# First layer's edge stage written out, with gathers by pair of sub-blocks and ring places read from a table

**Profiler page.** How to read it: one execution, slowest core, us unless ns; L and a number is a source line. 1 busy time by engine, 2 the same in 40 slices (tenths; PEclk the granted TensorE clock), 3 DMA queues, 4 the chain that set the end, 5 groups by cost and what they waited for, 6 DMA issues and landing times. The chain is left out here.

```text
span 4968.0 us, 73144 instructions
## 1 busy us (share of the span) xinstructions
PE 3615.9 (73%) x18686; PEld 2853.6 (57%) x18687; DVE 2782.5 (56%) x7241; ACT 2018.2 (41%) x6637; POOL 2051.4 (41%) x2092
## 2 busy tenths in 40 slices
PE   6677777795999457778778678776736555667995
PEld 3455555585888346666555566665624433456885
DVE  4477677646122456676566677765746665772112
ACT  0466666421222137667733567665310100121221
POOL 0566666000222025666611466663066666202221
PEclk9788878896999769999988799998857776878997
DMA  2566666353777656676633667664344443204556
GB/s 78 179 183 185 185 184 181 91 154 103 259 267 279 231 212 223 209 226 205 179 118 142 203 214 241 209 180 141 108 159 147 145 128 101 91 27 160 186 180 221
DMA packets 353503, 858.98 MB, mean 173 GB/s; under 512 B 52389, under 2 KB 162828, under 8 KB 344588
## 3 DMA queue, kind: packets, MB, share of 16 engines
q0 software_dynamic: 144384, 455.22, 30.4%
q1 hardware_dynamic: 208780, 399.80, 24.0%
HBM read 770.02 MB, written 84.81 MB: 172 GB/s over the span
## 5 line engine op out<-in xcount | busy, mean ns | idle before, releaser
L1867 POOL DMA_INDIRECT h<-h_table,src_of x944 | 923.2, 978 | 1028.8 <-PE ps L1905 504.0
L1881 PE MATMUL ps<-h,gat_layer_hot 128*128 128x261 f32 (+1 forms) x3136 | 875.8, 427 | 326.4 <-DVE h L2119 100.5
L1881 PEld LDWEIGHTS ps<-h,gat_layer_hot 128*128 128x128 f32 x3136 | 622.0, 209 | 492.7 <-issue 253.7
L2141 DVE TENSOR_TENSOR acc<-acc,ps 128x522 f32 (+1 forms) x696 | 420.1, 604 | 375.4 <-PE ps L1881 229.4
L745 POOL DMA_INDIRECT edges_rows<-kv_table,src_of x464 | 465.3, 1003 | 396.2 <-DVE edges_out_rows L844 141.5
L1970 ACT ACTIVATE h<-h,gat_shared 128x128 f32<-128x128 f32 x1872 | 582.7, 399 | 8.7 <-issue 6.4
L1867 POOL DMA_INDIRECT x<-h_table,src_of x448 | 434.4, 970 | 216.9 <-issue 109.8
L1881 PE MATMUL ps<-x,gat_layer_hot 128*128 128x261 f32 (+1 forms) x1504 | 422.6, 430 | 138.2 <-DVE x L2119 57.2
L1032 ACT ACTIVATE acc<-ps,moe_experts_b 128x256 f32<-128x256 f32 (+1 forms) x512 | 201.3, 444 | 612.5 <-PE ps L982 580.0
L1881 PEld LDWEIGHTS ps<-x,gat_layer_hot 128*128 128x128 f32 x1504 | 300.3, 210 | 216.0 <-DVE gat_layer_hot L2114 88.4
L982 PE MATMUL ps<-moe_experts_turned,moe_experts_w 128*128 128x256 f32 (+1 forms) x2048 | 402.6, 355 | 2.4 <-DMA moe_experts_w<-in_L_ffn_W 2.4
(11 more groups left out here) (379 smaller groups left out, 5951.1 us busy)
## 6 DMA issues: line engine op xcount, KB each, us to landing
moe_experts_w<-in_L_ffn_W SPq DMA_DIRECT2D x128, 1024.0 KB
gat_layer_hots<-hot_table SPq DMA_DIRECT2D x174, 562.0 KB
hot_table<-acc SPq DMA_DIRECT2D x58, 562.0 KB
h<-h_table,src_of POOLq DMA_INDIRECT x944
edges_dst_row<-dst_rows SPq DMA_DIRECT2D x58, 256.0 KB
acc<-src_rows SPq DMA_DIRECT2D x58, 256.0 KB
acc<-dst_rows SPq DMA_DIRECT2D x58, 256.0 KB
h_table<-h SPq DMA_DIRECT2D x10, 1280.0 KB
```

The lines of the kernel that those rows point to most:

```text
L1867: nc.gpsimd.indirect_dma_start(g.rows(t, e, 0, W), None, g.table, bass.IndirectOffsetOnAxis(ap=k.src_of[:, 2 * t + e:2 * t + e + 1], axis= ...
L1881: mm = nc.tensor.matmul(k.ps[t % S * PIECES + p][:, 0:PIECE], hot[:, t % HOTS, e, :], g.rows(t, e, p * PIECE, (p + 1) * PIECE), start=(e = ...
L2141: v.tensor_tensor(acc, acc, k.psum[:, t % S * PIECES:t % S * PIECES + PIECES, 0:PIECE], ALU.add).then_inc(added, 1)
```

**Old kernel.**

| | us |
|---|---|
| time, median of 3 | 4961.1 (4956.29 to 4968.75) |
| profiled execution | 4969.84 |
| its span in the trace | 4968.0 |
| first gather of the edge stage (L745) | starts at 143.5 |
| last gather of the edge stage (L745) | starts at 886.0 |
| 464 gathers of the stage, busy on GpSimd | 465.3 |
| busy over the whole span: TensorE / VectorE / ScalarE / GpSimd | 3615.9 / 2782.5 / 2018.2 / 2051.4 |

**Task.**

```python
q = (feat @ Wq.T + bq).reshape(n, H, HD)          # H = 8 heads, HD = 32
k = (feat @ Wk.T + bk).reshape(n, H, HD)
v = (feat @ Wv.T + bv).reshape(n, H, HD)
score = jnp.einsum('ehd,ehd->eh', q[edge_dst], k[edge_src])
score = jnp.clip(score / math.sqrt(HD), -10.0, 10.0)
...
ex = jnp.exp(score - smax[edge_dst])
den = jax.ops.segment_sum(ex, edge_dst, num_segments=n)
alpha = ex / den[edge_dst]
wv = jax.ops.segment_sum(alpha[:, :, None] * v[edge_src], edge_dst, num_segments=n).reshape(n, C)
y = wv @ Wp.T + bp
x = feat + y
...                                                # then feed-forward, experts, three further attention layers
```

**Change tried.** The first layer's edge stage is written out for all 232 items on all engines, instead of a loop over 12. GpSimd gathers each of the 208 pairs once (416 indirect DMAs where there were 464); two items that share a pair read the same place. So VectorE reads, for each item, the ring place and the number of pairs that must have landed from small tables into registers. SyncE waits for each pair's landing and passes it on as one count (`landed`), and waits until the last item of a pair has been weighed, then tells GpSimd (`freed`). The loads of destination rows move from SyncE to ScalarE. The products have three buffers in place of two. The preparation phase makes the tables.

```diff
-            ringed(dve, ITEMS, RING, [multiply, reduce, clip, None, weigh, None, None, add])
+            written(ITEMS, [multiply, reduce, clip, None, weigh, None, None, add])
...
+def written(n, steps):
+    depth = len(steps) - 1
+    for r in range(-depth, n):
+        for j, step in enumerate(steps):
+            if step and 0 <= r + depth - j < n:
+                step(r + depth - j)
...
+            for j in range(PAIRS):                                  # SyncE
+                sp.wait_ge(gathered[j % RING], (j // RING + 1) * 32)
+                sp.sem_inc(landed, 1)
+                i = j + AHEAD - RING
+                if 0 <= i < PAIRS - RING:
+                    done = sp.value_load(k.pair_done[0:1, i:i + 1], min_val=1, max_val=ITEMS)
+                    sp.wait_ge(weighted, done)
+                    sp.sem_inc(freed, 1)
...
-            for t in range(ITEMS):
-                r = t % RING
-                if t >= RING:
-                    pool.wait_ge(weighted, S + t - RING + 1)
+            for j in range(PAIRS):
+                r = j % RING
+                if j >= RING:
+                    pool.wait_ge(freed, j - RING + 1)
                 for s in range(2):
                     nc.gpsimd.indirect_dma_start(rows[:, r, s, :], None, k.kv_table,
-                                                 bass.IndirectOffsetOnAxis(ap=k.src_of[:, 2 * t + s:2 * t + s + 1], axis=0)
+                                                 bass.IndirectOffsetOnAxis(ap=k.pair_src[:, 2 * j + s:2 * j + s + 1], axis=0)
                                                  ).then_inc(gathered[r], 16)
...
+            def load(t):                                            # ScalarE
+                if t % 4 == 0:
+                    if t >= 4 * BATCHES:
+                        act.wait_ge(hot_t_made, t - 4 * BATCHES + 4)
+                    act.dma_start(dst_row[:, t // 4 % BATCHES, :], item_rows(k.dst_rows, t, 4)).then_inc(row_in[t // 4 % BATCHES], 16)
...
-            def multiply(t, r, i):
-                dve.wait_ge(gathered[r], (i + 1) * 32)
-                dve.wait_ge(q_made, ready(t, SH))
-                dve.wait_ge(reduced, t + S - 1)
-                v.tensor_tensor(prod[:, r % 2], psq[r % S][:, 0:2 * C].rearrange("p (s c) -> p s c", s=2), rows[:, r, :, 0:C], ALU.mult
+            def multiply(t):
+                at[t] = dve.value_load(k.item_place[0:1, t:t + 1], min_val=0, max_val=RING - 1)
+                need = dve.value_load(k.item_need[0:1, t:t + 1], min_val=1, max_val=PAIRS)
+                dve.wait_ge(landed, need)
+                dve.wait_ge(q_made, t + 1)
+                if t >= 3:
+                    dve.wait_ge(reduced, t - 2)
+                v.tensor_tensor(prod[:, t % 3], psq[t % S][:, 0:2 * C].rearrange("p (s c) -> p s c", s=2), rows[:, bass.ds(at[t], 1), :, 0:C].rearrange("p a s c -> p (a s) c"), ALU.mult
                                 ).then_inc(multiplied, 1)
...
+            c.mark(v.tensor_scalar(k.item_need[:], pair_of[32:33, :], 1.0, None, ALU.add))       # tables, in phase_items
+            c.mark(v.scalar_tensor_tensor(k.pair_done[:], iota_k[96:97, 0:PAIRS], 1.0, k.ps[4][96:97, 0:PAIRS], ALU.add, ALU.add))
+            c(v.tensor_scalar(turns[:], pair_of[:], float(-(-65536 // PLACES)), None, ALU.mult))
+            c(v.tensor_scalar(turns[:], turns[:], 16, None, ALU.arith_shift_right))
+            c(v.scalar_tensor_tensor(k.item_place[:], turns[64:65, :], float(-PLACES), pair_of[64:65, :], ALU.mult, ALU.add))
```

More of the change, by code:

```diff
@@ L36 @@
 GB = PAIRS // 2
+PLACES = 12
+AHEAD = 4
 NOWHERE = 4000
@@ L133, in staggered @@
         turn(done, r, n - done)
-def ringed(eng, n, ring, steps):
+def written(n, steps):
     depth = len(steps) - 1
-    steps = [s if s else (lambda t, r, i: None) for s in steps]
-    def turn(base, i, r, limit):
+    for r in range(-depth, n):
         for j, step in enumerate(steps):
[L143 to L154, removed]
+            if step and 0 <= r + depth - j < n:
+                step(r + depth - j)
 class Kit:
@@ L172, in __init__ @@
         self.acc = sb("acc", [P, TILES, ACCW], F32)
-        self.item_tile = sb("item_tile", [1, ITEMS + 8], I32)
+        self.tables = sb("tables", [P, ITEMS + 8], I32)
+        self.item_tile = self.tables[0:1, :]
+        self.item_need = self.tables[32:33, 0:ITEMS]
+        self.item_place = self.tables[64:65, 0:ITEMS]
+        self.pair_done = self.tables[96:97, 0:PAIRS]
+        self.pair_src = sb("pair_src", [P, 2 * PAIRS], I32)
         self.src_of = sb("src_of", [P, SUBP], I32)
@@ L251, in _ @@
             v.memset(k.ones[:], 1.0)
-            v.memset(k.item_tile[:], 0)
+            v.memset(k.tables[:], 0)
             dve.wait_ge(base, 2)
@@ L288, in phase_items @@
         stepped = ph.sb("stepped", [P, ITEMS])
+        reached, turns = ph.sb("reached", [P, PAIRS]), ph.sb("turns", [P, ITEMS], I32)
         tile_of, pair_of = ph.sb("tile_of", [P, ITEMS]), ph.sb("pair_of", [P, ITEMS])
@@ L345, in _ @@
             pe.wait_ge(fed, 2)
+            nc.tensor.matmul(k.ps[4][:, 0:PAIRS], k.ones[0:TILES - 1, :], reached[0:TILES - 1, :], start=True, stop=True)
             nc.tensor.matmul(k.ps[1][:, 0:ITEMS], k.ones[0:TILES - 1, :], stepped[0:TILES - 1, :], start=True, stop=True)
@@ L352, in _ @@
             pe.wait_ge(fed, 3)
+            for s in range(2):
+                for b in range(2):
+                    nc.tensor.transpose(k.ps[2][:, (2 * s + b) * GB:(2 * s + b + 1) * GB], src[0:GB, b, s * P:(s + 1) * P], k.ident[0:GB, 0:GB])
             for a, arr in enumerate((dst, src)):
@@ L400, in _ @@
             dve.wait_ge(made, 3)
+            v.tensor_copy(k.pair_src[:].rearrange("p (b g s) -> p s b g", b=2, s=2),
+                          k.ps[2][:, 0:4 * GB].rearrange("p (s b g) -> p s b g", s=2, b=2))
             for s in range(2):
@@ L696, in phase_attention_edges @@
     nc = k.nc
-    RING = 12
+    RING = PLACES
     S = 4
     SH = 6
-    BATCHES = RING // 4
+    LEAD = 5
+    BATCHES = 3
     W = C + HEADS0
@@ L717, in phase_attention_edges @@
         link_a, link_h = ph.sem("link_a"), ph.sem("link_h")
+        landed, freed = ph.sem("landed"), ph.sem("freed")
         psq, pso = k.ps[0:S], k.ps[S:2 * S]
@@ L722, in _ @@
         def _(sp):
[L723 to L735, removed]
+            for j in range(PAIRS):
[6 more added lines that the diff above has]
+                    sp.sem_inc(freed, 1)
         @block.gpsimd
         def _(pool):
-            for t in range(ITEMS):
-                r = t % RING
-                if t >= RING:
-                    pool.wait_ge(weighted, S + t - RING + 1)
+            for j in range(PAIRS):
+                r = j % RING
+                if j >= RING:
+                    pool.wait_ge(freed, j - RING + 1)
                 for s in range(2):
                     nc.gpsimd.indirect_dma_start(rows[:, r, s, :], None, k.kv_table,
-                                                 bass.IndirectOffsetOnAxis(ap=k.src_of[:, 2 * t + s:2 * t + s + 1], axis=0)
+                                                 bass.IndirectOffsetOnAxis(ap=k.pair_src[:, 2 * j + s:2 * j + s + 1], axis=0)
                                                  ).then_inc(gathered[r], 16)
-                if t == 1:
+                if j == 1:
                     nc.gpsimd.memset(k.acc[:, :, 0:W], 0.0).then_inc(cleared, 1)
@@ L761, in one_hot_t @@
+            def one_hot_t(t):
+                if t % 4 == 0:
+                    act.wait_ge(row_in[t // 4 % BATCHES], (t // RING + 1) * 16)
+                if t >= SH:
+                    act.wait_ge(q_made, t - SH + 1)
+                act.activation(hot_t[:, t % SH, :], dst_row[:, t // 4 % BATCHES, t % 4 * 256:(t % 4 + 1) * 256], ACT.Abs,
                                bias=minus_p[:, 0:1]).then_inc(link_a, 1)
                 act.wait_ge(link_a, t + 1)
-                act.activation(hot_t[:, r % SH, :], hot_t[:, r % SH, :], ACT.Relu, bias=one_col[:, 0:1], scale=-1.0
+                act.activation(hot_t[:, t % SH, :], hot_t[:, t % SH, :], ACT.Relu, bias=one_col[:, 0:1], scale=-1.0
@@ L764, in one_hot_t, with exps @@
                                ).then_inc(hot_t_made, 1)
[L766 to L769, removed]
+            def exps(t):
+                act.wait_ge(clipped, t + 1)
+                if t >= S:
+                    act.wait_ge(summed, t - S + 1)
+                act.activation(out_rows[:, t % S, :, C:W], score[:, t % S, :].rearrange("p (s h) -> p s h", s=2),
@@ L770, in exps, with one_hot @@
                                ACT.Exp).then_inc(exped, 1)
-            def one_hot(t, r, i):
+            def one_hot(t):
                 for s in range(2):
-                    last = act.activation(hot[:, r % S, s * P:(s + 1) * P], k.iota_row[:, 0:P], ACT.Abs,
-                                          bias=k.dst_in[:, bass.ds(2 * t + s, 1)], scale=-1.0)
+                    last = act.activation(hot[:, t % S, s * P:(s + 1) * P], k.iota_row[:, 0:P], ACT.Abs,
```

(58 more changed lines are left out.)

10 lines of the change are left out of this document (2 added, 8 removed).

**Predicted.** No engine alone was taken to bound the edge stage; 2.21 + 0.29 + 0.25 = 2.75 us an item instead of 3.20 saves 104 us over 232 items. 4961 - 104 - 2 = 4855, rounded to 4850 us, range 4775 to 4930.

**Outcome.** Run time went down by 0.55%.

The kernel after takes 4938.7 us (median of 8, 4932.48 to 4942.88), against 4966.9 us before, measured beside it (median of 8, 4956.29 to 4972.25): a ratio of 0.9945, 95% interval 0.9934 to 0.9956, or 28 us less. The profiled execution after has a span of 4930.1 us, before 4968.0.

The account below looks back on a forecast made before the run.

Parts of the forecast that it names:

- The stalls are loop ends: Edge stage: a good part of the stalls, such as 3.79 us before an add, was taken to be loop ends.
- Two more register reads cost 0.2 to 0.3 us an item: VectorE before each multiply: first use of two more registers is a wait, 0.29 us an item in the sum.
- 416 gathers lower GpSimd's floor: GpSimd in the edge stage: 416 gathers at 1.28 us give 533 us for 232 items, 2.30 us an item.
- Some stalls stay, 0.25 us an item: Edge stage written out: fetching straight code and close coupling of three engines leave about 0.25 us an item.
- The strongest way to the other side: Edge stage: stalls belong to register reads and stay; reads and relay add 0.6 us an item, about 5100 us; slower 0.08.
- The tables add some 2 us: Tables for the edge stage: making them was put at some 2 us of added time.
- SyncE's relay: SyncE in the edge stage: passing on landings and releases adds latency that places hide; no time counted.

**Why the prediction was wrong.**

The direction was right, the size wasn't: forecast were 4850 us and a range of 4775 to 4930, measured 4938.7 us, 28 us less than the 4966.9 us of before beside it. The main cause of so small a gain: the stalls before go with GpSimd's long runs of gathers, during which sequencers step at 0.7 us an instruction and TensorE's semaphore increments come late, and writing out doesn't touch that (37 gaps of VectorE over 1.5 us, 130 us of 600, before; 43 and 175 us with the stage written out alone; none with half of the gathers). With the change these gaps are gone, but in their place stand three register reads that fill the turn of VectorE's sequencer, 2.98 us against 2.21 us undisturbed. That the slow turn removes them by spacing the gathers is argued, not shown by itself. It rests on two things: with the two new reads made constants the turn was 2.21 us between stalls, and 38 gaps were back; and in the first 50 us, where the change issues its gathers without a pause, it stalls too.

- "The stalls are loop ends." This step failed. It rested on the stalls standing where loops turn and registers are read, and on idle time without a named release. Of the 37 gaps before only 4, 11.5 us of 130, stand at a turn of the loop. 27 do stand before an add, where the tile number is read, but the read isn't their cause either: the sequencer's steps are slow there, 0.7 us instead of 0.02 to 0.31, as are other steps in the same stretches. With the stage written out, a gather for each item as before, no loop and no new read, the kernel took 0.9966 (0.9949 to 0.9983) of the time before, and VectorE still stood still for up to 9 us at a time, now waiting for increments of matmuls that had been recorded long before. With place and need as constants, half of the gathers made the stalls go and the kernel took 0.9521 (0.9499 to 0.9542); half of TensorE's columns left it at 0.9862, as without.
- "Two more register reads cost 0.2 to 0.3 us an item." That the reads cost VectorE time was right; the term was mis-sized, and it isn't a wait at the first use of a register, as forecast, but the sequencer's own time. By the sequencer's rows a read takes 0.73 us (load 0.52, address 0.19, check 0.02), and three of them fill 1.99 us of the 2.98 us turn; the idle time ahead of each multiply is 0.7 us. I had taken the read before each add for free since VectorE showed no gap there. It wasn't free, it was hidden: the sequencer had time to spare in a turn of 2.21 us with one read, and has none with three. Moving the two reads to other places in the turn changed nothing (0.9947 against 0.9945), which a latency would have shown. The Trainium skill, in "DMA: Bandwidth & Descriptors", section "Latency and other measured facts", gives a floor of about 600 ns for a tensor_load, without saying from which memory; the loads measured here, from on-chip tables, are 0.31 and 0.52 us, so they lie below it, and it is with the two instructions behind it that a read comes to 0.52 to 0.74 us.
- "416 gathers lower GpSimd's floor." They do, to 2.25 us a turn (2 x 1.256 x 208 / 232), but that floor was never reached: GpSimd waited 186.6 us for places in 660. With places and needs as constants, so that the reads don't slow VectorE, the 48 gathers less did show: 678.5 us from the first add to the last, against 721.0 us with a gather for each item, both written out.
- "Some stalls stay, 0.25 us an item." In fact none over 1.5 us stayed once the ring was full, but for the wrong reason. Fetching straight code showed in no gap: with constants and half of the gathers VectorE was busy for 200 of 200 us in it. Reads and stalls don't add up: they stand in for each other. With only the number of landed pairs made a constant and the place still read, there were 705.0 us from the first add to the last and 35 gaps, against 698.0 us and no gap with both read.
- The strongest way to the other side was the stalls belonging to the reads and each item paying 0.6 us more. Its price for two reads, 0.6 us, was nearer to what they cost (0.7 us of idle time); the stalls, however, went.
- "The tables add some 2 us." They delay the first gather by 0.9 us (144.4 against 143.5). The first add came 7.7 us later, mostly through stalls while the ring is filled, which no term of the sum had.
- Of SyncE's relay I said that its latency is hidden, and so it was: with the relay kept, constants and half of the gathers, VectorE had no idle time.

TensorE's clock followed: before, it was granted 0.82 and its matmuls after a stall ran at the lower level (a query product of four matmuls took 2.07 us at 532.26; at the full clock, in the kernel written out with a gather for each item, 1.03 us); after, 1.00. The Trainium skill, in "TensorE: Matmul & The Clock Gate", section "HAM oscillation — how this bites in real kernels", says that gaps in TensorE's work let its clock fall again and again; the trace agrees: before, the clock went to the lower level at 531.8 us, in a pause of 3.4 us of TensorE. With half of the gathers the clock was full as well; but the clock isn't the cause, as stalls begin while it is full: before, the records have it full from 514.7 to 531.8 us, and VectorE stood still from 526.3; in the kernel written out with a gather for each item, full from 439.4 to 456.5 us, and VectorE stood still from 452.7.

What stays open is what in a long run of gathers (their issue, or what is on its way from them) slows sequencers and delays TensorE's increments, and where the limit lies: after the change a pair of gathers with the pause behind it takes on average 3.3 us (2.98 x 232 / 208) and no gap is left; with place and need as constants and a fill of 0.43 us on GpSimd behind each pair it takes 2.80 us, and 78 us of gaps and 22 bursts of increments are left; without the fill 2.51 us, 135 us and 29 bursts. Only these three spacings were tried, the first of them differs in VectorE's pace as well, and an idle pause of GpSimd without other changes was not tried.

**What to carry to other kernels.**

Before a register read is put into a turn, add up the sequencer's rows of the whole turn and not the gaps of its engine: a read that shows no gap can still have used up the sequencer's time, and moving it won't help. Where several engines stop and start again in the same moment with no release named, look at how long the sequencers' own instructions took, at the record of semaphore updates for bursts, and at what GpSimd was doing: a producer on GpSimd that runs flat out can slow its consumers, and a slower one can be faster. When a change removes stalls, ask whether it removed their cause or only slowed the engine that triggered them.

**What the runs showed of the hardware.**

- TensorE's semaphore increments reached VectorE and ScalarE up to 11.7 us after the matmuls' recorded ends while GpSimd issued gathers of 128 rows at 1.25 us each without a pause, and then came in a burst, 60 ns apart; runs of 8 to 16 such gathers were usual. With 104 to 106 GB/s instead of 178 to 184 it happened as well (24 bursts), and with a fill of 0.43 us after each two gathers too (22).
- In the same stretches, register and wait instructions on VectorE's and TensorE's sequencers took about 0.70 us each, where 0.02 to 0.31 us is usual: 256 of 2707 of VectorE's and 131 of 2131 of TensorE's before. Single ones occurred without long runs too: with the reads spread over the turn 25 of VectorE's 3162 after 200 us, without a gap.
- A fill of 0.43 us on GpSimd after each two gathers shortened the stage (642.3 us against 678.5 on another chip); the ratio went from 0.9862 (0.9839 to 0.9885) to 0.9826 (0.9806 to 0.9846), whose intervals just touch.
- The read of a 4-byte table entry into a VectorE register took 0.31 us for the tile (partition 0) and 0.52 us for place and need (partitions 64 and 32). Whether it is the partition or what VectorE does meanwhile was not tried.
